# Feed-forward bias: one 33-row matmul per output half tile, or a masked and gated VectorE addition to the residual tile

## The edit

The bias matmul is dropped from every group. The bias row is loaded on all 128 partitions and multiplied once by the mask for each use of the feed-forward (`fbm`). For each row tile one VectorE operation adds `fbm`, times the token's gate, to the residual tile before GpSimd adds the gated product. The gates `qsel` stay unscaled for that, and the scaled ones get a tile of their own. The rows that map features to clusters are kept in DRAM until the second mask, because their place is now shared with a work buffer. The bias no longer takes part in the scale of the weight, and its split is dropped.

```diff
@@ first part: weights, centroids, first gates @@
-            fb_hl = sb(p234, "fb_hl", [33, H], F16)
-            ones33 = sb(p234, "ones33", [33, P], F16)
+            fbm = sb(p234, "fbm", [P, H])
...
+                        sp.dma_start(fbm[:], fb.partition_broadcast(P)).then_inc(fb_in, 16)
...
+                        sp.wait_ge(rows_set, 1)
+                        sp.dma_start(hit_d, hit_rows).then_inc(hit_out, 16)
...
-                            if k == W_FIRST:
-                                hi_bias()
...
-                            if k == W_FIRST + 1:
-                                lo_bias()
@@ the steps, SyncE @@
+                        sp.wait_ge(pre_done, T * B)
+                        sp.dma_start(fbm[:], fb.partition_broadcast(P)).then_inc(fb4_in, 16)
+                        sp.wait_ge(mask_full, 2)
+                        sp.wait_ge(y_lo, 8 * B)
+                        sp.dma_start(hit_rows, hit_d).then_inc(hit_in, 16)
                         for o in range(NB4):
                             load_x4(o)
@@ TensorE, ffn @@
-                                pe.matmul(f_ps[:, half, :], fxT[:, t % 2, xp, c, :], wT[:, wp, c, cols], start=(n == 0), stop=False)
+                                mm = pe.matmul(f_ps[:, half, :], fxT[:, t % 2, xp, c, :], wT[:, wp, c, cols], start=(n == 0), stop=(n == 23))
                             if z == 24:
-                                pe.matmul(f_ps[:, half, :], ones33[:], fb_hl[:, cols], start=False, stop=True).then_inc(f_full, 1)
+                                mm.then_inc(f_full, 1)
@@ TensorE, ffn_direct @@
-                                pe.matmul(f4_ps[v % 4], fxT[:, n % 2, xp, c, :], wT[:, wp, c, cols], start=(i == 0), stop=False)
-                            pe.matmul(f4_ps[v % 4], ones33[:], fb_hl[:, cols], start=False, stop=True).then_inc(f_full, 1)
+                                mm = pe.matmul(f4_ps[v % 4], fxT[:, n % 2, xp, c, :], wT[:, wp, c, cols], start=(i == 0), stop=(i == 23))
+                            mm.then_inc(f_full, 1)
@@ VectorE @@
+                        dve.tensor_tensor(fbm[:], fbm[:], mask[:], ALU.mult).then_inc(fbm_done, 1)
+                        dve.wait_ge(fbm_done, 1)
+
+                        def add_bias(b, t):
+                            if not row(b):
+                                return
+                            n = T * b + t
+                            dve.wait_ge(x1_in[n % NX], 16 * (n // NX + 1))
+                            dve.scalar_tensor_tensor(out=x2_tile(b, t), in0=fbm[:], scalar=qsel[:, 0, n:n + 1], in1=x2_tile(b, t),
+                                                     op0=ALU.mult, op1=ALU.add).then_inc(pre_done, 1)
...
                                 elif j:
                                     evict(b + 1, j // 2 - 1)
+                                    if j != 4:
+                                        add_bias(b + 1, j // 4)
...
                                 evict(b + 1, 4 + hd)
+                                if hd % 2 == 0:
+                                    add_bias(b + 1, 2 + hd // 2)
                                 lo3(b - 1, hd, 1)
...
-                        for v in range(DIRECT):
+                        def add_bias4(k):
+                            o = turn_of[k]
+                            dve.wait_ge(x4_in[o % NB4], 16 * (o // NB4 + 1))
+                            dve.scalar_tensor_tensor(out=x4_tile(k), in0=fbm[:], scalar=qsel[:, 1, k:k + 1], in1=x4_tile(k),
+                                                     op0=ALU.mult, op1=ALU.add).then_inc(pre4_done, 1)
+
+                        scaled_direct(0)
+                        dve.wait_ge(fb4_in, 16)
+                        dve.tensor_tensor(fbm[:], fbm[:], mask[:], ALU.mult).then_inc(fbm_done, 1)
+                        dve.wait_ge(fbm_done, 2)
+                        add_bias4(RAW)
+                        for v in range(1, DIRECT):
                             scaled_direct(v)
-                            if 1 <= v <= RAW:
+                            if v % 2 == 0:
+                                add_bias4(RAW + v // 2)
+                            if v <= RAW:
                                 scaled_raw(2 * v - 2)
+                                add_bias4(v - 1)
                                 scaled_raw(2 * v - 1)
@@ GpSimd, add_ffn and add_out @@
-                            pool.wait_ge(x1_in[n % NX], 16 * (n // NX + 1))
+                            pool.wait_ge(pre_done, n + 1)
                             pool.wait_ge(fm_done, 8 * b + u + 1)
...
-                            pool.wait_ge(x4_in[o % NB4], 16 * (o // NB4 + 1))
+                            pool.wait_ge(pre4_done, bias_of[k] + 1)
                             pool.wait_ge(fm4_done, p + 1)
```

More of the change, by code:

```diff
@@ L138, in hybrid_layer @@
     wo_d = nc.dram_tensor("wo_scratch", (C, P, 2, H), F16).ap()
+    hit_d = nc.dram_tensor("hit_scratch", (NC, H), F16).ap()
     ctx_d = nc.dram_tensor("ctx_scratch", (B * G, T, P, P), F32).ap()
@@ L181, in hybrid_layer @@
         wo = part16(32, 48).rearrange("p (a c n) -> p a c n", a=2, c=C)
-        kq, signs, obias, cst, asg, asgf, ct0, fbx = (part32(2 * i, 2 * i + 2) for i in range(8))
-        cst, asg, asgf, fbx = cst[0:NC], asg[0:NC].bitcast(I32), asgf[0:NC], fbx[0:33]
+        kq, signs, obias, cst, asg, asgf, ct0 = (part32(2 * i, 2 * i + 2) for i in range(7))
+        cst, asg, asgf = cst[0:NC], asg[0:NC].bitcast(I32), asgf[0:NC]
         fw_raw = part32(16, 32).rearrange("p (c n) -> p c n", c=C)
@@ L495, in out_weight @@
                                     sp.dma_start(asg, assign.partition_broadcast(NC)).then_inc(small_in, 16)
-                                elif c == 3:
-                                    sp.dma_start(fbx, fb.partition_broadcast(33)).then_inc(small_in, 16)
                                 sp.dma_start(fw_raw[:, c], fw_o[c]).then_inc(fw_in, 16)
@@ L525, in _ @@
                         sp.wait_ge(fw_in, 16 * C)
-                        sp.wait_ge(small_in, 64)
+                        sp.wait_ge(small_in, 48)
                     @block.tensor
@@ L941, in hybrid_layer @@
         with ExitStack() as p234:
-            hit_rows = sb(p234, "hit_rows", [NC, H], F16)
+            y32c = sb(p234, "y32c", [P, 512])
+            hit_rows = y32c[0:NC].bitcast(F16)
             centT = sb(p234, "centT", [P, 2, C, NC], F16)
-            fb_hl = sb(p234, "fb_hl", [33, H], F16)
-            ones33 = sb(p234, "ones33", [33, P], F16)
+            fbm = sb(p234, "fbm", [P, H])
             hits = sb(p234, "hits", [P, 2, NC])
@@ L965, in hybrid_layer @@
                 cidf = sb(p2, "cidf", [NC, 1])
-                mx = sb(p2, "mx2", [P, C + 1])
+                mx = sb(p2, "mx2", [P, C])
                 m1, m2, sc = (sb(p2, n, [P, 3]) for n in ("m12", "m22", "sc2"))
@@ L981, in hybrid_layer @@
                 c_ps = ps(p2, "c_ps", [P, 512])
-                (max2, all2, sc2, w_turned, w_hi, w_lo, c_turned, c_hi, c_lo, misc2, inv2, cid_done, fw_max, fb_set, fb_hi) = (
+                (max2, all2, sc2, w_turned, w_hi, w_lo, c_turned, c_hi, c_lo, misc2, inv2, cid_done, fw_max, rows_set, hit_out, fb_in) = (
                     sem(n) for n in ("max2", "all2", "sc2", "w_turned", "w_hi", "w_lo", "c_turned", "c_hi", "c_lo", "misc2", "inv2",
-                                     "cid_done", "fw_max", "fb_set", "fb_hi"))
+                                     "cid_done", "fw_max", "rows_set", "hit_out", "fb_in"))
                 (cT_full, cT_hi, cT_lo, xb_done, o_full, x1_done, st_done, mv_done, var_done, rstd_done, xn_done, xT_full,
@@ L1043, in _ @@
                         sp.wait_ge(cq_in, 32)
+                        sp.wait_ge(fb_in, 16)
+                        sp.wait_ge(hit_out, 16)
                         for i in range(4):
@@ L1130, in hi_centroids @@
                                                  scale=sc[:, 1:2]).then_inc(c_hi, 1)
[L1132 to L1136, removed]
                         def hi_weights(k):
@@ L1189, in _ @@
                         dve.memset(ones[:], 1.0).then_inc(misc2, 1)
-                        dve.memset(fb_hl[:], 0.0).then_inc(fb_set, 1)
-                        dve.memset(ones33[:], 1.0).then_inc(fb_set, 1)
                         dve.wait_ge(misc2, 4)
@@ L1199, in centroid_max @@
                             dve.wait_ge(misc2, 6)
-                            dve.tensor_scalar(hit_rows[:], asgf, cidf[:, 0:1], None, ALU.is_equal)
+                            dve.tensor_scalar(hit_rows, asgf, cidf[:, 0:1], None, ALU.is_equal).then_inc(rows_set, 1)
                         def centroid_scale():
@@ L1219, in weight_max @@
                                 return
[L1220 to L1224, removed]
+                            dve.wait_ge(fw_max, C)
+                            dve.tensor_reduce(m1[:, 2:3], mx[:], AX.X, ALU.max).then_inc(max2, 1)
                         def weight_scale(k):
@@ L1230, in weight_scale @@
```

(16 more changed lines are left out.)

## The program it belongs to

```python
def _L0_ffn_ref(input, weight, bias, centroids, assignments):
    x = input.reshape(-1, shape[-1])
    dots = jax.nn.softmax(x @ centroids.T / TEMPERATURE, axis=-1)   # 64 centroids
    hits = dots > THRESHOLD
    query_sel = jnp.any(hits, axis=1)        # one gate per token
    cluster_sel = jnp.any(hits, axis=0)      # over all tokens
    row_sel = cluster_sel[assignments]       # one mask value per output feature
    dense = x @ weight.T + bias
    return jnp.where(query_sel[:, None] & row_sel[None, :], dense, 0)
...
x = x + _L0_attn_a_ref(_layernorm(x), ...)   # softmax attention, 32 heads
x = x + _L0_ffn_ref(_layernorm(x), ...)      # feed-forward, first use
x = x + _L0_attn_b_ref(_layernorm(x), ...)   # causal sigmoid attention, 4 heads
x = x + _L0_ffn_ref(_layernorm(x), ...)      # feed-forward, second use
```

## Baseline

| | before |
|---|---|
| median of 3 runs | 3384.23 us (3383.88 to 3388.84) |
| profiled execution, its own time | 3387.1 us |
| span of the profile | 3385.3 us |
| TensorE matmul busy | 3205.6 us (95%) |
| VectorE busy | 2189.8 us (65%) |
| ScalarE busy | 1745.6 us (52%) |
| GpSimd busy | 1927.5 us (57%) |
| mean granted TensorE clock | 0.99 of full speed |

### One profiled run, no edit

One profiled execution on the slowest core, in us unless ns is written; L12 is line 12 of the kernel. 1 busy time (PEld: TensorE's weight loads), 2 busy tenths in 40 slices (PEclk: granted clock), 3 DMA queues, 4 the chain that ended last, 5 costly groups with the idle time before them and its releaser, 6 DMA issues. The chain is left out here.

```text
span 3385.3 us, 62616 instructions
## 1 busy us (share of the span) xinstructions
PE 3205.6 (95%) x24256; PEld 1711.9 (51%) x24256; DVE 2189.8 (65%) x3858; ACT 1745.6 (52%) x2125; POOL 1927.5 (57%) x2065
## 2 busy tenths in 40 slices
PE   0899999999999999999999899998999999999999
PEld 0455555555555555555444455554555555554443
DVE  8377777777777777777788587774455555542311
ACT  3277777777777777777677422221345555552000
POOL 2277777777777777777676422221565555540422
PEclk9999999999999999999999899999999999999999
DMA  4122222222222222222334644443223222223533
GB/s 186 41 60 70 67 70 68 78 64 70 72 64 70 64 73 64 76 70 69 108 111 140 192 166 158 156 157 112 75 88 104 102 100 100 88 76 144 204 137 137
DMA packets 277524, 342.95 MB, mean 101 GB/s; under 512 B 92236, under 2 KB 206924, under 8 KB 276206
## 3 DMA queue, kind: packets, MB, share of 16 engines
q1 hardware_dynamic: 272558, 322.16, 30.0%
q10 hardware_dynamic: 4608, 16.78, 1.3%
q0 software_dynamic: 64, 0.01, 0.0%
HBM read 199.91 MB, written 138.42 MB: 100 GB/s over the span
## 5 line engine op out<-in xcount | busy, mean ns | idle before, releaser
L735 DVE TENSOR_REDUCE nmax<-ring_ps 128x1 f32<-128x512 f32 x1024 | 676.2, 685 | 418.2 <-PE ring_ps L536 415.6
L859 POOL TENSOR_TENSOR elo<-e,ehi 128x1024 f16<-128x1024 f32 x256 | 669.6, 2616 | 355.7 <-ACT ehi L672 355.7
L666 ACT ACTIVATE e<-st_ps,exp_scale 128x1024 f32<-128x1024 f32 x512 | 570.7, 1115 | 373.2 <-PE st_ps L546 308.2
L585 PE MATMUL proj_ps<-xnT,arena 128*128 128x512 f16 x3072 | 750.5, 381 | 3.3 <-DVE xnT L780 2.5
L672 ACT ACTIVATE ehi<-st_ps,exp_scale 128x1024 f16<-128x1024 f32 x512 | 568.6, 1110 | 0.0
L1596 PE MATMUL f_ps<-wT,fxT 128*128 128x512 f16 x1920 | 435.6, 381 | 2.9 <-DMA fxT<-xT_scratch 2.9
L585 PEld LDWEIGHTS proj_ps<-xnT,arena 128*128 128x128 f16 x3072 | 272.3, 97 | 286.9 <-ACT stage L684 11.7
L536 PE MATMUL ring_ps<-ks,qs 96*128 96x512 f16 x1024 | 397.2, 388 | 17.0 <-DVE nmax L735 17.0
L546 PE MATMUL st_ps<-qs,ks 98*128 98x512 f16 x1024 | 392.6, 383 | 12.0 <-ACT ehi L672 11.3
L563 PEld LDWEIGHTS ctx_ps<-v_sb,ehi 128*128 128x128 f16 x4096 | 312.5, 97 | 155.1 <-DVE sums L762 39.3
L563 PE MATMUL ctx_ps<-v_sb,ehi 128*128 128x65 f16 x4096 | 372.0, 192 | 14.0 <-DVE sums L762 12.7
(11 more groups left out here) (240 smaller groups left out, 4616.3 us busy)
## 6 DMA issues: line engine op xcount, KB each, us to landing
qk_scratch<-qk_hl SPq DMA_DIRECT2D x128, 256.0 KB, 2.3
fxT<-xT_scratch SPq DMA_DIRECT2D x64, 512.0 KB, 3.5
qs<-qk_scratch SPq DMA_DIRECT2D x192, 128.0 KB, 2.6
ks<-qk_scratch SPq DMA_DIRECT2D x192, 128.0 KB, 2.9
arena<-x_scratch SPq DMA_DIRECT2D x48, 512.0 KB, 4.3
ctx_scratch<-ctx SPq DMA_DIRECT2D x64, 256.0 KB, 3.0
xb<-in_L_attn_a_x_dram SPq DMA_DIRECT2D x32, 512.0 KB, 4.4
x_scratch<-xb SPq DMA_DIRECT2D x32, 512.0 KB, 2.6
```

The lines of the kernel that those rows point to most:

```text
L585: mm = pe.matmul(proj_ps[:], wqk[:, wp, c, H * qk + P * g:H * qk + P * g + P], xnT[:, b % 2, xp, c, :], start=(n == 0), stop=(n == 23))
L666: nc.scalar.activation(e32[:, half], st_ps[:, half], ACT.Exp, scale=exp_scale[:, 0:1]).then_inc(e32_done, 1)
L735: dve.tensor_reduce(nmax[:, h % 2, c:c + 1], ring_ps[:, ring_max(h, c) % 2, :], AX.X, ALU.max, negate=True).then_inc(ring_free, 1)
L859: nc.gpsimd.tensor_tensor(elo[:, h % 2, 2:4, :], e32[:, 1], ehi[:, h % 2, 2:4, :], ALU.subtract).then_inc(elo_pool, 1)
```

## Expected

The prediction took TensorE to bound the kernel where the change acts. Its terms summed as 3384 - 54 + 12 + 6 + 1 = 3349 us, with a range of 3331 to 3367 us.

## Measured

The kernel now needs 1.1% less time.

The changed kernel takes 3348.47 us (median of 4 runs, 3343.6 to 3351.1) against 3385.25 us for the kernel before in the same runs. The ratio is 0.9888, with a 95% interval of 0.9875 to 0.9902, so 37 us are gained. The profiled execution of the changed kernel took 3343.6 us, the quickest of its four. It is 43.5 us shorter in span than the profile before, and 3.7 us of that arise in the softmax attention, whose code is the same: the output projection starts at 1901.35 us in place of 1905.04 us. I therefore count by stretches. "Steps" runs from the first matmul of the first feed-forward to the first `direct` matmul, and "end stage" from there to the end of the span.

The account below looks back on a forecast made before the run.

Parts of the forecast that it names:

- The cost of a bias matmul: Groups of 24 matmuls in the tail: each bias matmul costs TensorE about 0.42 us, 128 of them 54 us.
- The 12 us lost in the steps: Attention steps: tile 1's bias addition delays the last transposed piece 1.2 to 2.3 us in seven steps, say 12 us.
- 1 us for the mask product: Ahead of the first eviction: the product of bias and mask adds about 1 us.
- The 6 us in the end stage: Final stage: VectorE and GpSimd need 6 to 7 us against a group's 5.18 us, eight groups; 6 us added.
- The way to a slower kernel: Bias operations and GpSimd slow each other: seven steps 6 us longer, final stage 15 us, giving 3387 us; slower 0.03.

## Review

### Why the prediction held, and which step of it was wrong

The main cause of the gain is that TensorE, which sets the pace, loses 128 bias matmuls that cost it 0.42 us each, 54 us in all. With those matmuls alone left out the kernel took 3340.0 us, 46 us less than before; with the additions and the rest of the change it took 3348.5 us. By the traces 6.6 of these 8.5 us lie in the steps and the end stage, and the rest is within the scatter of the runs.

**The cost of a bias matmul.** The prediction took 0.42 us from the distance from one group's start to the next, 5.60 us, less 24 matmuls at 0.216 us. Groups now start 5.18 us apart, and the end stage without additions is 19.9 us shorter for 48 groups, 0.415 us each. This step held. What it did not say is why the price is twice that of a neighbour: with the same matmul on 128 rows in place of 33 the groups came 5.39 us apart, so 0.21 us is for its 512 columns and 0.21 us for the 33 rows. The Trainium skill, page "TensorEngine Tiling (Array Packing)", section "Key Properties", says that a change of the tiling mode drains TensorE. The measured 0.21 us fits that, if a matmul on 33 rows runs in another mode than one on 128; no trace here shows the mode.

**The 12 us lost in the steps.** The prediction said that the bias addition of tile 1 would delay the last transposed piece, which VectorE scales and subtracts ahead of the attention scores, by 1.2 to 2.3 us in seven steps. This step failed in its cause. TensorE's wait for that piece before the first attention scores of a step did grow, from 3.3 to 12.7 us, but in the kernel without bias matmuls and without additions it was 12.0 us as well. Before the scores ScalarE and VectorE work for about 10 us in one chain (transposed pieces, the eviction of a feed-forward piece, the subtraction of the values, the last piece), and in the kernel before this chain already ended 0.54 us after TensorE was ready. The prediction had no term for what TensorE's saving loses there. In a middle step of the kernel without bias matmuls the wait is 2.27 us. TensorE is ready 0.84 us sooner, for two of the eight bias matmuls of a step lay in that stretch, and the chain is 0.94 us longer, because the subtraction of the values takes 3.18 us in place of 2.24 us beside a GpSimd operation. Of 33 us taken from TensorE in the steps, 26 us came through. With the values' subtraction moved behind the last piece the wait vanished, and that kernel took 3326.7 us.

**What the additions cost in the steps.** The prediction's 12 us and 1 us for the mask product were meant for them, and they cost 1.2 us net: 740.5 us for the steps with them, 739.3 us without. (A second trace of the same steps has 741.6 us, so the cost is 1 to 2 us.) In the middle steps they even shortened a step, 81.25 us against 81.85 us. The trace shows how. Without the addition the values' subtraction started 0.03 us behind a GpSimd operation of 2.13 us and took 3.18 us. With it, the addition came first and took 1.28 us, GpSimd was the one held up, and the subtraction took its plain 1.22 us. So 1.28 us of new work displaced 1.96 us of hold-up. This is a matter of luck in the order: with the values' subtraction out of the chain the additions and the small rest of the change cost 8.9 us in the steps. Moving tile 1's addition to an earlier place gained nothing (3348.3 us): there it held a 128x1 operation of GpSimd up to 1.34 us, ScalarE waited 1.14 us for that operation, and the chain to the scores ended as late as before the move.

**The 6 us in the end stage.** The prediction had VectorE and GpSimd need 6 to 7 us for a group and its share of additions, against 5.18 us, for eight groups, with part of it absorbed by four buffers. Measured: 6.0 and 7.0 us in turn, TensorE waiting 4.6 us, and 5.4 us more of end stage than in the kernel that leaves the additions out there. This step held in mechanism and size.

**The sum.** It was 54 less 12, 6 and 1 us. By the traces it is 54 less about 8 (lost in the steps by an earlier TensorE, additions or not), 1.2 (additions in the steps) and 5.4 us (additions in the end stage), 39.5 us over the two stretches. The medians give 37 us, with runs of the changed kernel spread over 7.5 us. The 12 us were meant for additions that cost 1 to 2 us. They came near the total only because some 8 us of TensorE's saving never reached the time, which the prediction did not count. That the median is within 1 us of the 3349 us forecast is luck; that the gain is 54 us less a smaller loss is not.

**The way to a slower kernel.** It needed the steps to become bound by VectorE and GpSimd. In 67 us of a middle step they are busy 42.91 and 38.14 us, and the added operations mostly found idle time.

### What to carry to other kernels

Price a small matmul between large ones by the distance of the groups around it, not by its columns: here one on 33 rows cost 0.42 us, and on 128 rows 0.21 us. When work is taken from the engine that sets the pace, look first for the waits it already has, however short: a wait of 0.55 us in a step says that another chain ends just after it. What is then saved on the pacing engine while that chain runs is lost, and what is saved before the chain begins is not: here 26 of 33 us came through. Look also for what the earlier start makes collide, as it did for the subtraction and GpSimd's operation. An operation in such a chain that runs far over its time alone is the first candidate; moving it behind the awaited piece gave 13 us in one kernel and 7 us in the other.

### What the runs showed of the hardware

A VectorE operation with two operands in SBUF and a GpSimd one with operands in SBUF held each other up in these traces, nearly as if they took turns. The 128x1024 subtraction took 1.22 us alone and 3.18 us when a GpSimd operation of 2.13 us had begun 0.03 us before; the sum of both is 3.35 us. In the other order GpSimd's 128x1 operation took 1.89 us in place of 0.26 us while VectorE ran two such operations back to back. The Trainium skill, page "SBUF — State Buffer", section "Who interferes with whom", says that a VectorE instruction with two SBUF inputs contends with a GpSimd instruction that reads SBUF, that the lock between them is exclusive, and that the order of issue decides which of them blocks. The numbers here agree. What I had not expected is that a further such operation can make the chain shorter, by arriving before GpSimd's. It can also reach a third engine: where VectorE's addition held GpSimd's 128x1 operation up to 1.34 us, ScalarE waited 1.14 us for its result.

The same matmul with 512 columns costs 0.21 us more on 33 rows than on 128 between matmuls on 128 rows.
